# Graph layers on one core: gather indices staged by four tiles instead of eight

### Which function is being tuned?

```python
def _L1_gnn_ref(h, src, dst, etype, norm, weight, w_comp, bias_param):
    hsrc = h[src]
    coef = w_comp[etype]
    msg = jnp.zeros((hsrc.shape[0], weight.shape[2]), dtype=h.dtype)
    for b in range(weight.shape[0]):
        msg = msg + hsrc @ weight[b] * coef[:, b][:, None]
    msg = msg * norm
    node_repr = jax.ops.segment_sum(msg, dst, num_segments=h.shape[0])
    node_repr = node_repr + bias_param
    return jax.nn.relu(node_repr)
...
x = _layernorm(x + _L1_gnn_ref(x, src, dst, edge_type_32, edge_weight1, ...), axis=-1)
```

### What does the change do?

Indices of gathers are staged by four tiles. `idx` has four parts of four columns. ScalarE copies the indices of four tiles after each bank's copy-out, and not those of eight after every second one. POOL waits for `s_stage1` ahead of each four tiles. The number of gathers and all other work are the same.

```diff
-        idx = sb("idx", [P, 2, HALF], I32)
+        idx = sb("idx", [P, NQ, QUAD], I32)
...
             def gather_ring(w, i, left_out):
 
-                for b in range(2):
-                    pool.wait_ge(s_stage1, w * (TILES // HALF) + i * 2 + (b + 1))
+                for b in range(NQ):
+                    pool.wait_ge(s_stage1, w * (TILES // QUAD) + i * NQ + (b + 1))
                     pool.sem_inc(s_turn)
-                    for j in range(HALF):
-                        q = b * HALF + j
+                    for j in range(QUAD):
+                        q = b * QUAD + j
                         if q in PICKS or q == left_out:
                             continue
                         g.indirect_dma_start(G[:, q, :], None, x1_dram[:, :],
...
-            for b in range(2):
-                a.copy(idx[:, b, :], src_i[:, b * HALF:(b + 1) * HALF]).then_inc(s_stage1, 1)
+            for b in range(NQ):
+                a.copy(idx[:, b, :], src_i[:, b * QUAD:(b + 1) * QUAD]).then_inc(s_stage1, 1)
...
-                    if q % 2 == 1:
-
-                        t0 = i * RING + (RING + (q // 2) * HALF)
-                        a.copy(idx[:, q // 2, :], src_i[:, bass.ds(t0, HALF)]).then_inc(s_stage1, 1)
+                    t0 = i * RING + (RING + q * QUAD)
+                    a.copy(idx[:, q, :], src_i[:, bass.ds(t0, QUAD)]).then_inc(s_stage1, 1)
```

### What did one profiled run look like?

One profiled execution on the slowest core, in us unless ns is written; L12 is line 12 of the kernel. 1 busy time (PEld: TensorE's weight loads), 2 busy tenths in 40 slices (PEclk: granted clock), 3 DMA queues, 4 the chain that ended last, 5 costly groups with the idle time before them and its releaser, 6 DMA issues.

```text
span 733.2 us, 20615 instructions
## 1 busy us (share of the span) xinstructions
PE 616.9 (84%) x5045; PEld 492.7 (67%) x5045; DVE 578.9 (79%) x1863; ACT 269.6 (37%) x624; POOL 507.7 (69%) x582
## 2 busy tenths in 40 slices
PE   3369999999986089989989999989999999999872
PEld 1239999999984056767767777757766767777661
DVE  8999999999858986787767787767777777777656
ACT  1567777777725731211212222122211221221113
POOL 2047777777786576777777777777777777777752
PEclk9979999999998589999999999999999999999995
DMA  6052223222310332222222223222222222322213
GB/s 169 10 171 74 79 75 80 76 78 77 80 42 0 95 78 63 67 67 71 71 69 69 68 74 73 65 73 72 72 68 68 67 69 68 70 70 66 68 28 88
DMA packets 37681, 52.97 MB, mean 72 GB/s; under 512 B 10565, under 2 KB 25558, under 8 KB 37606
## 3 DMA queue, kind: packets, MB, share of 16 engines
q0 software_dynamic: 17504, 35.88, 20.1%
q1 hardware_dynamic: 16352, 13.88, 6.2%
q10 hardware_dynamic: 3750, 2.44, 1.4%
HBM read 46.56 MB, written 5.60 MB: 71 GB/s over the span
## 4 chain that ended last, share of the span: by engine, by line
POOL 34%; DVE 23%; issue 22%; PE 10%; DMA 5%; DVEq 2%; ACT 1%; ACTq 1%; POOLq 0%; SPq 0%
POOL keys_room L627 31%; DVE keys_room L1256 6%; PE misc L1012 4%; DMA keys_room<-x_dram,idx 4%; DVE oh_src L1255 3%; POOL late L534 3%; DVE sum L1277 2%; PE ring_ps L1056 2%; DVE Y L1277 2%; DVE stats L1400 1%; DVEq L1277 1%; PE z_ps L1070 1%; PE z_ps L905 1%; PE misc L1119 1%; ACTq L380 1%
## 5 line engine op out<-in xcount | busy, mean ns | idle before, releaser
L627 POOL DMA_INDIRECT keys_room<-x_dram,idx x355 | 338.6, 954 | 118.1 <-issue 108.7
L1012 PE MATMUL misc<-Xparts,sum 128*128 128x384 bf16 x1300 | 236.6, 335 | 7.0 <-DVE keys_room L1427 6.9
L1418 DVE TENSOR_TENSOR sum<-misc,node_id 128x3200 bf16<-128x3200 f32 x53 | 184.7, 3485 | 14.5 <-PE misc L1000 13.4
L1012 PEld LDWEIGHTS misc<-Xparts,sum 128*128 128x128 bf16 x1300 | 130.2, 102 | 86.8 <-DVE keys_room L1427 9.7
L809 ACT COPY late<-ring_ps 128x384 f32<-128x384 f32 x104 | 49.8, 479 | 288.5 <-PE ring_ps L1056 282.1
L905 PE MATMUL z_ps<-room,Xparts 128*128 128x216 bf16 x1200 | 150.0, 256 | 2.3 <-DVE Y L1277 2.3
L534 POOL DMA_INDIRECT late<-xs_dram,idx x128 | 123.0, 961 | 40.0 <-issue 37.5
L1056 PE MATMUL ring_ps<-room,keys_room 128*128 128x96 f32 x816 | 118.5, 279 | 29.4 <-DMA keys_room<-x_dram,idx 29.0
L1056 PEld LDWEIGHTS ring_ps<-room,keys_room 128*128 128x128 f32 x816 | 108.9, 193 | 42.2 <-DMA keys_room<-x_dram,idx 36.0
L724 ACT CAST room<-ring_ps 128x300 bf16<-128x300 f32 x288 | 114.6, 412 | 35.1 <-PE ring_ps L896 23.2
L905 PEld LDWEIGHTS z_ps<-room,Xparts 128*128 128x128 bf16 x1200 | 111.4, 97 | 12.5 <-DVE Y L1277 4.4
(11 more groups left out here) (193 smaller groups left out, 468.4 us busy)
## 6 DMA issues: line engine op xcount, KB each, us to landing
G_rows<-x_dram SPq DMA_DIRECT2D x544, 0.5 KB
G_rows<-x_dram ACTq DMA_DIRECT2D x480, 0.5 KB
keys_room<-x_dram,idx POOLq DMA_INDIRECT x355
types<-in_edge_type_dram SPq DMA_DIRECT2D x28, 192.0 KB
late<-xs_dram,idx POOLq DMA_INDIRECT x128
types<-in_edge_type_dram SPq DMA_DIRECT2D x27, 64.0 KB
x_dram<-Xs SPq DMA_DIRECT2D x6, 256.0 KB
out_dram<-Y SPq DMA_DIRECT2D x12, 128.0 KB
```

What stands on the lines that cost most here:

```text
L627: g.indirect_dma_start(G[:, q, :], None, x1_dram[:, :], bass.IndirectOffsetOnAxis(ap=idx[:, b, j:j + 1], axis=0)).then_inc(s_g[q], 16)
L1012: last = t.matmul(misc[0][:, 0:3 * D], oh_pick[:, n, h, :], Xparts[:, h, :, :].rearrange("p c f -> p (c f)"), start=(h == 0), stop=(h == H ...
L1418: v.tensor_tensor(oh_pick[:, n, :, :], misc[1][:, n * P:(n + 1) * P].unsqueeze(1).to_broadcast([P, HB, P]), node_id[:, :].unsqueeze(2).to_ ...
```

### What were the times without the change?

| | before |
|---|---|
| median of 3 runs | 733.09 us (732.05 to 733.36) |
| profiled execution | 734.99 us |
| its span | 733.2 us |
| PE busy | 616.9 us (84%) |
| DVE busy | 578.9 us (79%) |
| POOL busy | 507.7 us (69%) |
| ACT busy | 269.6 us (37%) |

### What did the forecast say?

POOL's gathers in layer 2 were taken to bound the kernel; only index waits, 6.1 us net, could be won. 2.6 us for the first two and 1.1 for nine others make 3.7: 733.1 - 3.7 = 729.4 us, range 727.3 to 732.6.

### Did it help?

The kernel needs nearly the same time, 0.37% less.

The changed kernel takes 728.88 us (median of 16 runs, 726.89 to 732.40) beside 731.9 us of the kernel before on the same chips (16 runs, 729.65 to 734.12). The ratio is 0.9963, 95% interval 0.9949 to 0.9977: 2.7 us won (1 - 0.9963 of 731.9), with an interval from 1.7 to 3.7 us; the two medians themselves stand 3.0 us apart. The profiled execution after took 728.79 us, its span is 726.9 us. The profiled execution before, at 734.99 us, was longer than any of the 16 runs of its kernel, so the two traces stand further apart (6.3 us of span) than the medians do.

The account below looks back on a forecast made before the run.

Parts of the forecast that it names:

- POOL sets the pace: Layer 2: POOL's 355 gathers, busy 338.6 us with 118.1 us idle before them, bound the time; PE follows.
- the wait of ring 1: First index wait, 1.77 us at 272.28, net 1.47: POOL would not wait at all, 1.47 us won.
- the nine smaller waits: The other nine index waits, 3.76 us in sum, net about 1.1 us, were expected to vanish.
- the wait of ring 2: Second index wait, 3.87 us at 293.35: indices ready at 290.7, POOL about 2.6 us earlier, the first 1.47 included.
- the start as 2.6 us: The first two index waits, at 272.28 and 293.35 us, together make POOL about 2.6 us earlier.
- the added waits and copies are free: Two more POOL waits and two 0.20 us ScalarE index copies per ring should cost nothing; the gap stays 0.30 us.
- The strongest way to the other side: 52 added POOL waits cost about 0.1 us each, 5.2 us against 3.7: 734.6 us; slower by over 0.2% given 0.07.
- the tail is unchanged: Behind layer 2's last gather, the remaining time was taken to stay the same.

### Why was the prediction right, and where it was off?

**The main cause.** Layer 2 works in rings of 16 tiles, numbered from 0, and each ring reuses the places in which the one before had its gathered rows. POOL issues 355 gathers one after the other, and its last gather sets when TensorE can finish. Before, it sometimes stood still ahead of tile 0 of a ring, until TensorE had multiplied all of the eight tiles whose places it needed; with places given back by four it never stands still. A kernel with all of the change's copies and waits, but with places given back by eight, took 733.06 us (ratio to before 1.0005, 0.9983 to 1.0027) and had 4.2 us of such waits; the changed kernel has none and a ratio of 0.9963 (0.9949 to 0.9977). Between those two only the counts waited for differ, the intervals don't touch, and the last gather starts 3.8 us sooner after the first (444.9 against 448.7 us). The gap of the ratios, 0.0042, is 3.1 us. The signal that gives places back is also the one that hands POOL the indices, and no kernel here took the two apart.

**That POOL sets the pace** was right. In the trace before and those of the five other kernels, the gathers' stretch less POOL's waits is 444.5 to 445.7 us. The Trainium skill, "DMA: Bandwidth & Descriptors", section "SWDGE vs HWDGE vs iDMA", says that software on GpSimd computes the descriptors of such transfers. The trace agrees: a gather keeps POOL busy for 0.94 us, with 0.30 us between two.

**Which waits vanish.** Of the 11 waits for an index told before, four were real: 1.77, 3.87, 0.79 and 0.85 us, all ahead of the first tile of a ring (rings 1, 2, 7 and 19). The last two:

```profile
378.94 0.95 POOL L627 DMA_INDIRECT keys_room<-x_dram,idx  x1 [0.79 <-ACT idx L815]
...
585.01 0.95 POOL L627 DMA_INDIRECT keys_room<-x_dram,idx  x1 [0.85 <-ACT idx L815]
```

The forecast had the wait of ring 1 vanish, and so it did: 1.47 us forecast, 1.46 measured from the first gather. It had the nine smaller waits vanish, 1.1 us net; that was right too, and the two above hold nearly all of it. For the wait of ring 2 it was off. It had indices ready at 290.7 us, which left about 2.4 us of waiting there, and in the trace after nothing is left: POOL came to ring 2 not 2.6 but 5.0 us earlier, counted from the first gather.

**Why ring 2 was off.** The forecast held TensorE, and with it ScalarE's copy-out ahead of ring 2, where they stood in the trace before. In the trace after this copy-out came 2.6 us earlier, counted from the first gather. Of this, 2.0 us don't come from the earlier release: they lie between the trace before and that of the kernel with places given back by eight, in which TensorE's clock stayed up. In the trace before, the clock had fallen at 274 us, and one group of 25 matmuls took 5.91 us in place of 4.23. The other 0.6 us came with the change; that it is because rows were gathered earlier is argued from the order of the work.

**The size** forecast was 3.7 us, and 2.7 us were measured (1.7 to 3.7). That it came this close is in part luck, as two errors offset each other: one term was too small for the profiled execution (2.6 us up to ring 2, and 5.0 in the traces), and the profile that it was read from, with its fall of the clock, had longer waits than a trace at full clock. Where the clock stayed up with places given back by eight, the wait at ring 2 was 1.82 us and all waits together were 4.2 and not 6.1 us net. The forecast time of 729.4 us was helped in the same way. It started from 733.1 us, the median of three runs, where 16 later ones gave 731.9, so that a start 1.2 us too high met a gain 1.0 us too large. Of the 3.8 us that POOL won in the traces against the kernel with places given back by eight, the ratios show 3.1 us; the rest is within their uncertainty.

**What the forecast didn't see** is that the places of the waits hang together. It added them up one by one, the start as 2.6 us. With release by four in the first three rings alone, the waits of the start shrank to 0.4 us net, but POOL then stood 2.12 us ahead of ring 4 and 1.39 us ahead of ring 7, and the time was 731.31 us (ratio 0.9994, 0.9973 to 1.0015). With release by four in the later rings alone it was 732.25 us (1.0004, 0.9987 to 1.0021). With four for tiles 0 to 7 of all rings and eight for tiles 8 to 15, the time was 729.62 us (0.997, 0.9954 to 0.9985), but a wait of 1.75 us arose at tile 8 of ring 2. POOL's lead is kept only if all later releases let it come earlier. That it is lost again otherwise is read from the traces: over the kernel with places given back by eight throughout, release by four in the first three rings brought 2.6 us at the start of ring 2, and 0.15 us were left of them at ring 7.

**That the added waits and copies are free** was right as far as can be measured: 52 more waits of POOL left its gaps at 0.30 us, and the kernel with them and without the earlier release took the time of before, within 1.2 us less and 2.0 us more. The strongest way to the other side, 0.1 us for each added wait, would have shown there as 5.2 us, a ratio of 1.007, which lies outside the interval. The row from which the forecast read that a wait with nothing late costs nothing was the wrong one, though. The gather at 480.29 us is tile 15 of ring 12, which has no wait of its own; the boundary is the next gather, the first of ring 13, and its gap happens to be the same:

```profile
481.54 0.95 POOL L627 DMA_INDIRECT keys_room<-x_dram,idx  x1 [0.30 <-issue]
```

**That the tail is unchanged** holds for the pair of traces: 30.4 us from the start of the last gather to the end before, 30.7 us after (733.2 - 702.8 and 726.9 - 696.2). It isn't fixed in itself, though: other traces have 28.4 us, as the last section shows.

### What carries over to other kernels?

- In a ring buffer whose producer is the bottleneck, read the producer's waits for free places net of its usual gap between two instructions. That sum is about what giving places back in smaller parts can win, here 4.2 us in a trace at full clock. Once it is zero, smaller parts still should win nothing; no run here tried them.
- Give places back more finely in the whole loop, not only where the profile shows a wait. A producer that comes earlier finds the next coarse release and waits there instead.
- One trace can hold an event that its median runs don't have. If a wait is long behind a stretch with a lower granted clock, count on the shorter one that it would be at full clock, here 1.82 in place of 3.87 us.

### What did the runs show of the hardware that was not expected?

**TensorE's clock fell in one trace and not in others with the same work.** Windows of 2 us from 270 to 278 us: length, busy time of PE, PEld, DVE, ACT and POOL, granted clock of TensorE, DMA share, GB/s. First the kernel before, then the kernel after:

```profile
270.00:272.00 2.00, 1.19 (x9) 0.86 (x7) 1.79 (x2) 0.58 (x2) 0.51 (x1) 1.00 0.32 79
272.00:274.00 2.00, 1.24 (x7) 0.92 (x7) 2.00 (x1) 0.48 (x1) 1.41 (x2) 1.00 0.08 16
274.00:276.00 2.00, 2.00 (x9) 1.11 (x10) 1.59 (x4) 0.12 (x1) 1.42 (x2) 0.66 0.21 53
276.00:278.00 2.00, 2.00 (x8) 0.99 (x7) 0.00 (x0) 0.46 (x2) 1.66 (x2) 0.50 0.28 65
```

```profile
270.00:272.00 2.00, 1.53 (x11) 1.21 (x10) 1.60 (x2) 0.57 (x2) 1.70 (x2) 1.00 0.32 89
272.00:274.00 2.00, 1.51 (x11) 1.18 (x12) 2.00 (x1) 0.28 (x1) 1.39 (x3) 1.00 0.14 34
274.00:276.00 2.00, 2.00 (x14) 1.22 (x13) 1.78 (x4) 0.29 (x2) 1.51 (x2) 1.00 0.27 67
276.00:278.00 2.00, 2.00 (x14) 1.10 (x12) 0.09 (x1) 0.57 (x2) 1.57 (x2) 1.00 0.30 74
```

Before, TensorE had worked for 2.4 of 4 us, waiting for gathered rows in between, and then had a granted clock of 0.66 and 0.50, the latter the level of 1.2 GHz. After, it had worked for 3.0 of 4 us and stayed at 1.00, 2.4 GHz. The fall cost 1.7 us (5.91 - 4.23) in that trace. The same 25 matmuls before, and in the kernel with the change's copies and waits but places given back by eight:

```profile
274.20 5.91 PE L1012 MATMUL misc<-Xparts,sum 128*128 128x384 bf16 x25
```

```profile
274.46 4.23 PE L1010 MATMUL misc<-Xparts,sum 128*128 128x384 bf16 x25
```

The four experiments also stayed at 1.00 from 264 to 288 us, two of them with places given back by eight at this point, so I don't credit the change with it. What made it fall in the one trace stays open.

**It falls in the tail as well, in some executions.** The 25 matmuls that pick tile 13 of the last ring, in the kernel before, in the kernel after, and in the one with rings 1 to 3 alone:

```profile
699.18 5.28 PE L1119 MATMUL misc<-Xparts,sum 128*128 128x384 bf16 x25
```

```profile
692.90 5.03 PE L1117 MATMUL misc<-Xparts,sum 128*128 128x384 bf16 x25
```

```profile
695.03 4.23 PE L1119 MATMUL misc<-Xparts,sum 128*128 128x384 bf16 x25
```

In the first two the granted clock was down to 0.50 around these matmuls, and the tail from the last gather to the end was 30.4 and 30.7 us. In the third it stayed at 1.00 and the tail was 28.4 us (727.9 - 699.5). All six traces fall into these two groups: with places given back by eight throughout the clock fell as well and the tail was 31.0 us; with the later rings alone and with the first half alone it stayed up, and the tail was 28.5 and 28.6 us. A difference of 2 us between two single traces is thus no more than this clock can make, and the size of a change as small as this one has to come from many runs.

**Gathers took a median of 944 or 947 ns by trace, whatever the width of the index copies.** The kernel after, the one with copies and waits alone and the one with rings 1 to 3 alone had 944 ns. That before had 947 ns, and those with the later rings alone and with the first half alone, with the same four-column copies as the first three, had 947 ns too. Over 355 gathers that is 1.1 us. There is one trace of each kernel, so whether it differs by kernel or by execution stays open.
